# Gathering the expert rows without a bounds check, with padding slots clamped to the last row

### What does this kernel compute?

```python
x = x + _layernorm(attn(_layernorm(x), Wq, Wk, Wv, Wo))      # x: (4, 512, 512)
xt = _layernorm(x).reshape(T, D)                             # T = 2048, D = 512
probs = softmax(xt @ router_w.T)                             # E = 64
top_w, top_i = top_k(probs, 8)
comb[t, top_i] = top_w / sum(top_w)                          # (T, E), else 0
for e in range(64):                                          # F = 128
    h = silu(xt @ Wg[e].T) * (xt @ Wu[e].T) @ Wd[e].T
    routed += comb[:, e, None] * h
shared = sigmoid(xt @ Wse.T) * (silu(xt @ Wsg.T) * (xt @ Wsu.T) @ Wsd.T)
x = x + _layernorm((routed + shared).reshape(B, S, D))
```

### Which lines change?

The gather loses its bounds check, and the register with the last row's number goes. VectorE's copy of a tile's 128 token numbers into the index, which added 0, becomes a minimum with the last row's number, 2047, so that a padding slot's index is 2047 and its row is read. The scatter keeps its bounds check and its own index, made from the same table, so that padding slots are still written nowhere.

```diff
             def gather(q):
                 pool.indirect_dma_start(rows[:, q, :], None, x2_rows,
-                                        bass.IndirectOffsetOnAxis(ap=idx[:, q, 0:1], axis=0), bounds_check=last_row,
-                                        oob_is_err=False).then_inc(s_gather[q], 16)
+                                        bass.IndirectOffsetOnAxis(ap=idx[:, q, 0:1], axis=0)).then_inc(s_gather[q], 16)
...
-            last_row = pool.to_reg(B * S - 1)
             last_sum = pool.to_reg(TABLES * B * S - 1)
...
             def stage_gather(t, q):
 
-                dve.tensor_scalar(idx[:, q, 0:1], token_i[:, bass.ts(t, 1)], 0, None, ALU.add).then_inc(s_idx, 1)
+                dve.tensor_scalar(idx[:, q, 0:1], token_i[:, bass.ts(t, 1)], B * S - 1, None, ALU.min).then_inc(s_idx, 1)
```

### Where does the old version spend its time?

How to read it: one execution, slowest core, us unless ns; L and a number is a source line. 1 busy time by engine, 2 the same in 40 slices (tenths; PEclk the granted TensorE clock), 3 DMA queues, 4 the chain that set the end, 5 groups by cost and what they waited for, 6 DMA issues and landing times.

```text
span 1164.8 us, 24407 instructions
## 1 busy us (share of the span) xinstructions
PE 1068.5 (92%) x6269; PEld 721.7 (62%) x6270; DVE 668.9 (57%) x2306; ACT 505.4 (43%) x1421; POOL 610.8 (52%) x634
## 2 busy tenths in 40 slices
PE   5999899899999979988869999999999999999954
PEld 3655566555566545655547777776777776767721
DVE  5666566556666668867644544554444444444448
ACT  3666576566666644446622222222222222222224
POOL 4434333333333313321148888887888887788810
PEclk9999999999999999989989999999999999999988
DMA  9700000000000052100169989999999999998788
GB/s 318 290 2 1 3 1 1 2 2 1 1 2 2 1 202 79 55 28 19 56 205 215 221 199 252 245 233 232 253 234 250 240 236 264 269 222 172 118 274 324
DMA packets 66279, 166.73 MB, mean 143 GB/s; under 512 B 15378, under 2 KB 17170, under 8 KB 66080
## 3 DMA queue, kind: packets, MB, share of 16 engines
q0 software_dynamic: 38496, 83.95, 33.0%
q1 hardware_dynamic: 27712, 81.88, 19.8%
HBM read 119.85 MB, written 62.65 MB: 157 GB/s over the span
## 4 chain that ended last, share of the span: by engine, by line
PE 74%; DMA 12%; DVE 6%; issue 4%; ACT 2%; POOL 1%; DVEq 0%; SPq 0%; POOLq 0%; ACTq 0%
PE ps L971 16%; PE ps L710 15%; PE ps L982 8%; PE ps L769 7%; DMA sum_rows<-x_t,idx 6%; DMA x_t<-x_rows,idx 5%; PE ps L827 4%; PE ps L955 4%; PE ps L739 4%; PE ps L789 4%; PE ps L863 2%; PE ps L724 2%; PE ps L879 2%; PE ps L843 1%; PE ps L977 1%
## 5 line engine op out<-in xcount | busy, mean ns | idle before, releaser
L971 PE MATMUL ps<-big,work 128*128 x1264 | 300.1, 380 | 0.0
L464 POOL DMA_INDIRECT sum_rows<-x_t,idx x157 | 249.9, 1592 | 55.8 <-issue 45.7
L971 PEld LDWEIGHTS ps<-big,work 128*128 128x128 f32 x1264 | 228.7, 191 | 24.8
L458 POOL DMA_INDIRECT x_t<-x_rows,idx x159 | 166.2, 1045 | 58.7 <-issue 31.7
L710 PE MATMUL ps<-big 128*128 128x384 f32 x512 | 179.2, 493 | 2.1 <-ACT big L528 1.7
L664 ACT ACTIVATE work<-ps 128x512 f32<-128x512 f32 x159 | 95.0, 597 | 188.0 <-PE ps L955 136.3
L384 POOL TENSOR_TENSOR work<-qkv_all,rope_sb 128x256 f32<-128x256 f32 x64 | 46.8, 730 | 241.9 <-ACT qkv_all L533 241.9
L982 PE MATMUL ps<-big,work 128*128 x314 | 160.9, 594 | 1.8 <-issue 1.7
L955 PEld LDWEIGHTS ps<-ident_sb,x_t 128*128 128x128 f32 x636 | 78.1, 142 | 107.4 <-issue 73.9
L1076 DVE CUSTOM_DVE_ANT_0 ps<-ps,mask_sb 128x128 f32<-128x128 f32 (+3 forms) x256 | 120.6, 513 | 24.1 <-PE ps L739 23.4
L552 ACT ACTIVATE work<-ps,neg_max 128x128 f32<-128x128 f32 (+3 forms) x256 | 132.5, 528 | 3.3 <-DVE neg_max L1076 2.4
(11 more groups left out here) (183 smaller groups left out, 1444.9 us busy)
## 6 DMA issues: line engine op xcount, KB each, us to landing
big<-experts SPq DMA_DIRECT2D x65, 768.0 KB, 14.2
sum_rows<-x_t POOLq DMA_DIRECT2D x4, 2048.0 KB
big<-sum_rows SPq DMA_DIRECT2D x8, 768.0 KB, 9.5
x_rows<-work SPq DMA_DIRECT2D x16, 256.0 KB, 2.0
sum_rows<-attn_t POOLq DMA_DIRECT2D x2, 2048.0 KB
out<-x_sb SPq DMA_DIRECT2D x16, 256.0 KB, 5.8
x_sb<-x SPq DMA_DIRECT2D x3, 1024.0 KB, 9.6
x_t<-sum_rows SPq DMA_DIRECT2D x4, 768.0 KB, 13.0
```

What stands on the lines that cost most here:

```text
L458: pool.indirect_dma_start(rows[:, q, :], None, x2_rows, bass.IndirectOffsetOnAxis(ap=idx[:, q, 0:1], axis=0), bounds_check=last_row, oob_i ...
L464: pool.indirect_dma_start(all_sums, bass.IndirectOffsetOnAxis(ap=idx[:, q, 1:2], axis=0), y_sb[:, q, :], None, bounds_check=last_sum, oob_ ...
L971: mm = pe.matmul(ps[:, 2 + p, 0:GATEUP], rows_t[:, p, c, :], w_ring[:, slot, c * GATEUP:(c + 1) * GATEUP], start=(c == 0), stop=(c == DC - 1))
```

### How fast was the old version?

| What | Value |
| --- | --- |
| Median of three runs | 1165.45 us |
| The profiled execution: its time, its span | 1166.61 us, 1164.8 us |
| TensorE busy (matmul) | 1068.5 us (92%) |
| GpSimd busy | 610.8 us (52%) |
| Gathers (L458), x159: busy, mean of one | 166.2 us, 1045 ns |
| Scatters (L464), x157: busy, mean of one | 249.9 us, 1592 ns |
| First gather starts, last scatter starts | 590.8 us, 1112.1 us |
| First scatter starts | 605.6 us |
| DMA queue of GpSimd over the whole span | 38496 packets, 83.95 MB |
| Share of the chain that ended last: TensorE, DMA | 74%, 12% |

### Faster or slower?

The kernel needs nearly the same time, 0.43% less.

The changed kernel takes 1162.08 us in the median of ten runs (1158.0 to 1163.94), the kernel before 1166.69 us in ten runs beside it (1163.73 to 1170.32). The ratio is 0.9957 with a 95% interval of 0.9941 to 0.9973: 4.6 us faster, where about 7 us slower was forecast. The profiled execution took 1160.85 us, its span 1159.0 us.

The account below looks back on a forecast made before the run. The prediction took the DMA engines to bound the expert loop: 484 + 30 = 514 us against 506, 8 us more, with the gather's saving not counted. It expected 1172 us, 8 times in 10 between 1152 and 1192.

Parts of the forecast that it names:

- GpSimd as the pace: Expert loop: GpSimd issues gather and scatter back to back, 3.25 us a tile, ahead of TensorE's 3.13 us.
- What the gather would save: Gather's 1.05 us on GpSimd: may shorten by an unknown amount; at most 0.12 us a tile usable, about 19 us.
- The cost of the padding rows: Gather's DMA: 3,968 added rows, 9.1 MB, at 152 ns a packet 38 us of all engines at most; 30 taken.
- The DMA engines as the next limit: Expert loop: engines 95.6% busy, 22 us free; they need about 514 us where the loop takes 506, 8 us more.
- The way to the other side: Expert loop: check a good part of gather's 1.05 us, extra packets fit, TensorE's pace, about 1150 us; chance of faster 0.27.

### Why was the prediction wrong?

**The main cause.** The kernel became 4.6 us faster because GpSimd, which issues a gather and a scatter for each of the 157 tiles and sets the pace of the expert loop, needs 59 ns less for a gather without a bounds check (986 ns instead of 1045): from gather to gather it took 3.19 us instead of 3.25. The kernel with the same clamped indices and the same extra 9.13 MB, but with the check, took 1168.09 us, and the whole change beside it 1162.19 us: the check is worth 5.9 us. Clamping the slots and reading the padding rows cost 1.3 us (1168.09 against 1166.81 us, ratio 1.0012 with an interval of 1.0002 to 1.0022). The difference is the gain. That GpSimd's time is what counts was shown by giving it time back. With a memset ahead of each gather that lengthened the pass from 3.19 to 3.22 us the changed kernel took 1165.22 us, and with one that lengthened it to 3.38 us 1187.72 us, 3.0 and 25.5 us more than without, where 151 passes make 4.5 and 28.7 us (two occasions, with the kernel before at 1166.81 and 1166.66 us). The memsets touch neither a check nor a transfer. Nor did landings of scatters hold GpSimd: where one came last before an instruction of GpSimd, the idle time was no longer than the usual 0.30 us.

**GpSimd as the pace: right.** The prediction read this from the timeline, where gather and scatter follow each other with a fixed 0.30 us between them, 3.25 us a tile, and TensorE does a tile in 3.13 us. The Trainium skill says in "DMA: Bandwidth & Descriptors", section "SWDGE vs HWDGE vs iDMA", that the descriptors of GpSimd's transfers are computed in software, on its own cores. The trace agrees in that an option of the transfer, the check, shows in the issuing instruction: 59 ns over 128 rows.

**What the gather would save: left out.** The prediction said that no row showed by how much the gather would get shorter, put a ceiling of 19 us on it, and then counted nothing of it, since in its sum the DMA engines set the loop's length. It was 0.06 us a pass, about half of the 0.12 us to TensorE's pace, and 9 us over 151 passes, of which 5.9 us came out in the time. As the DMA engines did not set the length, this was the term that decided the sign.

**The cost of the padding rows: the step that failed.** The prediction counted 3,968 packets that were not sent before, at the mean of 152 ns each, 38 us of all DMA engines at most, and took 30; that put the engines' need at 484 + 30 = 514 us, over the loop's 506. But the packets were there before: the count is 38,496 in both, two rows of a gather share one packet, and only the size of those with padding changed. All packets of GpSimd's queue together took 384.9 and 379.4 us of all engines in two traces of the kernel before and 395.5 and 397.3 us in two of the change: 11 to 18 us more. The packets of the gathers alone took 20 to 26 us more (118 us before, 138 and 143 us after), but the same 16,384 packets of the scatters took less (225 and 220 us before, 217 and 213 us after). With 11 to 18 us in place of 30 the prediction's own sum comes to 495 to 502 us, under the loop's 506, and no loss comes out of it. What the clamped slots and the added rows did cost, with the check kept, was 1.3 us.

**The DMA engines as the next limit: not tested, and the share a loose measure.** The prediction took 95.6% busy to mean that 4.4%, or 22 us, were left, and that a need beyond the loop's length makes the loop longer. The 11 to 18 us fit into those 22, so no run shows what a larger need would have done. But the share says only roughly what still fits. Between 700 and 900 us it was 99.9% after the change, and 101% in two stretches of 50 us of the loop, and the loop was shorter. The engines moved 265 GB/s where it was 241 before; by an estimate from the share, 4.4 points of it left room for some 11 GB/s. In "Perfetto Trace Analysis", section "Identifying the Most-Contended Engine", the Trainium skill calls the occupancy of the 16 DMA engines misleading and has one look at the use of HBM instead; the trace agrees, with 24 GB/s more at 4.3 points more of occupancy.

**The way to the other side** that the prediction named was this one, at 1150 us: the check a good part of the gather's time, and the engines' share one that lets more packets in. Its direction was right and its size too large: the gather stayed GpSimd's and the loop's pace at 3.19 us and did not fall to TensorE's 3.13 us.

**What stays open.** 59 ns over 151 passes are 9 us, and 5.9 us came out. In the two traces of the change, steps that are longer than the median add up to 5.1 and 8.4 us, in those of the kernel before to 5.7 and 4.7 us, and with the check and the padding rows to 2.0 us, in an execution 2.7 us under its kernel's median. That a GpSimd pass closer to TensorE's hides fewer of TensorE's own waits would fit these; but with the longest memset, at 3.38 us a pass, the longer steps still made 4.1 us, single executions scatter by as much, and it wasn't settled. Nor is it known why the changed kernel with a memset of one column, too short to lengthen the pass, took 1159.33 us, 2.9 us less than without it.

### What carries over to other kernels?

When one engine issues all the indirect transfers of a loop back to back, and no other engine needs longer for a pass, its instruction times plus the fixed gaps are the loop's pace. Tens of nanoseconds in an option of the transfer (here 59 ns for a bounds check, against a minimum on VectorE of the same 154 ns as the addition it replaced) are then worth up to that times the passes, here 5.9 us of 9. Before charging a transfer that a check seems to have suppressed, compare counts of packets and bytes separately: a slot that moves no bytes can still have its packet. And a DMA share near 100% is a reason to look for waits on landings, not a bound by itself: here it stood at 99.9% while the loop got shorter.

### What did the runs show that was not expected?

A memset of one column on GpSimd ahead of each gather, on record with a mean of 645 ns, cost no time: it was on record from before the end of the scatter, ended 0.12 us after it, and used up part of the fixed 0.30 us; the kernel with it took 1159.33 us, the one without 1162.19 us beside it, a difference that no run explains in full. Of a memset's length only what exceeded that gap counted, 0.04 us for 72 columns and 0.20 us for 256. The busy time of such an instruction in the profile says little about its price.

The chain that ended last changed its face between executions of one kernel: in the loop of the changed kernel, between 605 and 1105 us, landings of gathers and scatters made up 4.1% of it in one trace (2.4 and 1.7) and 21.2% in the other (10.9 and 10.3), in executions of 1160.85 and 1164.97 us. Where two engines run within 2% of each other (3.19 and 3.13 us), the chain follows now one and now the other, and the lengths of their passes say more.
